# State-space stage of an eight-core kernel: the multiply by C moves from the end of a head's step to right behind the scan

**Trace summary.** How to read it: one execution, slowest core, us unless ns; L and a number is a source line. 1 busy time by engine, 2 the same in 40 slices (tenths; PEclk the granted TensorE clock), 3 DMA queues, 4 the chain that set the end, 5 groups by cost and what they waited for, 6 DMA issues and landing times. The chain is left out here.

```text
span 1043.7 us, 12077 instructions; the slowest of 8 cores (1033.3 to 1043.7 us)
## 1 busy us (share of the span) xinstructions
PE 747.1 (72%) x4382; PEld 290.4 (28%) x4392; DVE 511.4 (49%) x1007; ACT 528.3 (51%) x577; POOL 225.6 (22%) x284
## 2 busy tenths in 40 slices
PE   0424999598999899989802886666448480799897
PEld 0211342133323342323301322222034120343335
DVE  0400345265435644445266479999865070465023
ACT  0013768576697659778501399888404200345410
POOL 0003424352345424544311000000015500000001
PEclk9956999898999989999855879999678755799989
DMA  3511311210121012200022000000002432000000
GB/s 89 153 43 51 89 30 46 83 41 12 20 91 69 1 31 79 81 2 1 1 78 97 1 1 0 1 0 1 0 4 68 123 91 72 6 2 3 1 0 21
DMA packets 44467, 41.23 MB, mean 40 GB/s; under 512 B 18480, under 2 KB 37040, under 8 KB 43988
## 3 DMA queue, kind: packets, MB, share of 16 engines
q1 hardware_dynamic: 44392, 40.29, 12.9%
HBM read 33.01 MB, written 7.27 MB: 39 GB/s over the span
## 5 line engine op out<-in xcount | busy, mean ns | idle before, releaser
L1223 ACT ACTIVATE b_E<-b_psS,itau 128x1024 f32<-128x1024 f32 (+1 forms) x320 | 308.1, 1036 | 117.1 <-PE b_psS L1129 58.9
L1129 PE MATMUL b_psS<-b_Q,b_K 98*128 98x512 f16 (+3 forms) x768 | 176.2, 345 | 43.2 <-issue 19.5
L1253 POOL TENSOR_TENSOR b_E<-b_E,visible 128x256 f32<-128x256 f32 (+1 forms) x160 | 151.8, 963 | 223.5 <-ACT b_E L1223 213.6
L1149 PE MATMUL b_psO<-b_E,b_V 128*9 128x512 f32 (+3 forms) x1408 | 149.9, 500 | 10.3 <-POOL b_E L1253 10.3
L1129 PEld LDWEIGHTS b_psS<-b_Q,b_K 98*128 98x128 f16 x768 | 62.7, 101 | 175.2 <-issue 74.2
L2426 ACT ACTIVATE ao_E<-ao_psS 128x1024 f32<-128x1024 f32 (+2 forms) x48 | 42.3, 882 | 114.1 <-PE ao_psS L2362 114.1
L124 POOL TENSOR_SCALAR p_rstd<-p_stats 128x4 f32<-128x4 f32 (+1 forms) x10 | 2.3, 228 | 411.9 <-DVE p_stats L117 411.9
L2440 DVE TENSOR_REDUCE ao_mx<-ao_psM 128x1 f32<-128x512 f32 (+1 forms) x80 | 54.4, 691 | 71.3 <-PE ao_psM L2374 38.4
L1731 PE MATMUL p_psZ<-Bp,ident_bf 128*128 128x512 bf16 x184 | 58.6, 430 | 41.7 <-DVE p_u L1822 37.1
L1283 DVE COPY b_OT<-b_psO 128x512 f32<-128x512 f32 x32 | 22.0, 686 | 120.2 <-PE b_psO L1149 120.2
L1842 DVE TENSOR_TENSOR_SCAN p_st<-p_st,p_sq 128x1024 f32<-128x1024 f32 x32 | 73.0, 2282 | 1.2 <-ACT p_sq L1783 1.2
(11 more groups left out here) (261 smaller groups left out, 1047.5 us busy)
## 6 DMA issues: line engine op xcount, KB each, us to landing
b_Q<-q SPq DMA_DIRECT2D x36, 256.0 KB
x<-in_x SPq DMA_DIRECT2D x3, 1024.0 KB, 11.4
b_Q<-q SPq DMA_DIRECT2D x24, 128.0 KB
b_K<-k SPq DMA_DIRECT2D x36, 64.0 KB
q<-b_qp SPq DMA_DIRECT2D x16, 128.0 KB
k<-p_k_parts SPq DMA_DIRECT2D x4, 384.0 KB, 3.0
x<-k SPq DMA_DIRECT2D x3, 384.0 KB
v<-p_vx SPq DMA_DIRECT2D x2, 544.0 KB, 3.2
```

The source lines that it names most:

```text
L1129: last = pe.matmul(out[:, h, :], K[g][0:ROWS, 0, kt * P:(kt + 1) * P], Q[g][0:ROWS, h0 + h, qc * CH + q0:(qc + 1) * CH], start=True, stop= ...
L1149: last = pe.matmul(psO[s % 2][row:row + M, q0:CH], v[:, kt, 0, :], e[:, h, :], start=kt == 0, stop=kt == (qc + 1) * TPC - 1)
L1223: act.activation(view(E[t % E_RING], B_JOBS[t]), view(slot(("scores", t)), B_JOBS[t]), ACT.Exp, scale=c.itau[:, 2:3]).then_inc(e_ready, 1)
L1253: last = pool.tensor_tensor(e, e, c.visible[:, :].unsqueeze(1).broadcast_to([P, B_JOBS[t][2], P]), ALU.mult)
```

**Timings so far.**

| | value |
|---|---|
| median of 3 runs (lowest to highest) | 1046.2 us (1045.03 to 1050.2) |
| the profiled execution's own time | 1045.48 us |
| its span, slowest core | 1043.7 us |
| PE busy in the span | 747.1 us (72%) |
| DVE busy in the span | 511.4 us (49%) |
| ACT busy in the span | 528.3 us (51%) |
| L1842 DVE scan, x32 | 73.0 us busy, 2282 ns each, 1.2 us idle before |
| L1822 DVE clamp, x32 | 38.2 us busy, 1194 ns each, 6.6 us idle before |
| L1849 DVE multiply with C, x32 | 38.9 us busy, 1216 ns each, 0.1 us idle before |
| L1779 ACT decays, x32 | 36.7 us busy, 1148 ns each, 15.8 us idle before |

**Computes.**

```python
delta = softplus(delta_bias[..., :, None] + B_ssm[..., None, :])   # b, l, 32 heads, 128 states
def step(hst, d_t):
    hst = exp(d_t * A) * hst + d_t * d_t
    return (hst, hst)
_, hs = scan(step, h0, d_seq)
y = einsum('blhn,bln->blh', hs, C_ssm)
y_full = (y[..., None] + xg * Dp).reshape(b, l, dm) * gate
return y_full @ Wo
```

**Change tried.** In each step of VectorE's loop the multiply with C, with its wait for the scan just issued, moves ahead of the clamp of head q+2 and of the skip-and-gate work. Nothing else differs; the operations, their shapes and their number stay.

```diff
                         dve.tensor_tensor_scan(st[U[q]][:, :], st[U[q]][:, :], sq[q % RQ][:, :], 0.0, ALU.mult, ALU.add).then_inc(scan_ok, 1)
+                        dve.wait_ge(scan_ok, RQ + i + 1)
+                        dve.tensor_tensor(st[U[q]][:, :], st[U[q]][:, :], m["CT"][:, ds(b * S, S)], ALU.mult).then_inc(prod_ok, 1)
                         nxt = ahead(b, q, 2, last)
                         if nxt:
                             step_sizes(*nxt)
                         if q == 17:
                             skip_and_gate(b, 0)
-                        dve.wait_ge(scan_ok, RQ + i + 1)
-                        dve.tensor_tensor(st[U[q]][:, :], st[U[q]][:, :], m["CT"][:, ds(b * S, S)], ALU.mult).then_inc(prod_ok, 1)
                     skip_and_gate(b, 1)
```

**Estimate beforehand.** The prediction took VectorE to bound the stage: a base of 1046.2 us plus 3.5 us for 29 steps longer by 0.12 us gave 1049.7 us. It predicted 1049.5 us, with a range of 1046.3 to 1052.0 us.

**Outcome.** Run time went up by 0.68%.

| | before | changed |
|---|---|---|
| median (lowest to highest), 20 runs each | 1049.74 us (1043.33 to 1081.01) | 1053.74 us (1048.08 to 1077.55) |
| ratio to before, 95% interval | | 1.0068 (1.0043 to 1.0093) |
| the profiled execution's own time | 1045.48 us | 1058.03 us |
| its span, slowest core | 1043.7 us | 1056.2 us |
| first scan to last scan, every core | 139.9 to 140.0 us | 144.1 to 144.2 us |

By this ratio the changed kernel is slower by 0.43 to 0.93%. The ratio leaves out the runs in which half of the chip's cores were slower at a lower granted clock; without the five longest runs of the kernel before (1061.72 to 1081.01 us) and the two longest of the changed one (1065.14 and 1077.55 us), the medians are 1046.3 and 1053.5 us. Over all 20 runs the kernel before took 1049.74 us; its 3 runs known ahead of the prediction had a median of 1046.2 us.

A forecast was written before the change was run, and what follows sets the result against it.

The forecast's parts named there:

- VectorE bounds the stage, so its step decides: In the stage's full steps VectorE is busy 26.00 of 26.00 us, ScalarE 23.13, TensorE 17.68; VectorE's step length counts.
- The step grows by 0.12 us, 3.5 us in all: VectorE's loop: the multiply starts 2.32 us behind its scan; the step goes from 4.45 to 4.57 us, over 29 steps.
- First step and last two free: Stage's ends: the first step waits for ScalarE anyway, the last two heads have no clamp between; no added time.
- The later clamp starts no new wait of VectorE: Full steps: clamp, decays and squares come 1.1 us later; of a 3.4 us margin before the next scan 2.3 us stay.
- the tail is the same as before: End of the stage: the earlier product helps TensorE's sums but sets no end; nothing added to the sum.
- Within 0.5% as the likeliest, at 0.82: Whole kernel's time: chance 0.82 within 0.5%, 0.15 slower by over 0.5%, 0.03 faster by over 0.5%.
- The way to come out not slower: Later stages, 800 to 1043 us: TensorE's granted clock 0.015 above 0.82 gives back 3.3 us, time stays 1046.4 us.

**Why the time went up, and what the prediction had right and wrong.**

The main cause is that the multiply with C now waits on the scan issued just ahead of it. In these kernels VectorE starts an operation that has no wait on the one ahead about 0.08 us before that one's recorded end, and one that waits for it 0.04 us after: the multiply starts 2.32 us behind the scan's start where the clamp had started 2.20 us behind it. So a step grew from 4.448 us (48.93 us for 11 steps) to 4.592 us (55.10 us for 12); 0.12 us of it is the wait, and 0.02 us come from the clamp, which takes 1.21 us in its new place instead of 1.19 us. The step of head 17, with the skip-and-gate work in it, grew as much (7.09 to 7.24 us), and 29 x 0.144 = 4.2 us is what the stage grew by on every core, 140.0 to 144.2 us. With the multiply taken from the head before, everything else in the changed order, the step was 4.45 us again and the kernel's ratio to before 0.9996; with a needless wait put ahead of the clamp as well, the step grew to 4.72 us and the ratio was 1.0088.

- **VectorE bounds the stage, so its step decides: right.** In the changed kernel, too, its scans waited for another engine only at the first two heads, 1.0 us in all. ScalarE waited more (18.5 us instead of 13.0 us for the clamp) and it cost nothing.
- **The step grows by 0.12 us, 3.5 us in all, because the multiply loses its early start: mechanism right, size too small.** The step was summed as 2.32 + 1.14 + 1.11 = 4.57 us. The 1.11 us was the distance from clamp to multiply before; in the new order it is the distance from clamp to scan that counts, and that measured 1.13 us. The step was 4.59 us, 4.2 us in all.
- **First step and last two free: right.** The first step took 4.89 us in both kernels (607.88 to 612.77 and 614.52 to 619.41), set by ScalarE's squares.
- **The later clamp starts no new wait of VectorE: right, though the lateness was put too low.** The clamp starts 3.46 us behind the scan instead of 2.20 us, 1.26 us later and not 1.1 us. ScalarE's squares still end 2.4 us ahead of the scan that needs them (644.58 and 646.96 us on the slowest core). With each multiply moved to the step after, the clamp starts 3.32 us behind the scan and the step is 4.45 us.
- **The predicted time, 1049.5 us, and its range to 1052.0 us: wrong.** The sum was a base of 1046.2 us, 3.5 us for the stage and nothing for the rest of the kernel ("the tail is the same as before"); it gives 1049.7 us, and 1053.74 us was measured. Over all 20 runs two terms were too small: the base, a median of 3 runs, was 1049.74 us, and the stage took 4.2 us more instead of 3.5 us. That these two make up what was missing is partly luck. Without the five longest runs before and the two longest of the changed kernel, the medians are 1046.3 and 1053.5 us: the base then holds, the increase is 7.2 us, and only 4.2 us of it lie in the stage. The other 3 us belong to the rest of the kernel, which the sum had put at nothing; what they come from isn't shown. In either reading the range, which ended 2.3 us above the sum, had no room for 3 us of scatter outside the stage.
- **Within 0.5% as the likeliest, at 0.82: too sure.** The ratio was 1.0068 (1.0043 to 1.0093), that is 7.1 us on 1049.74 us, an outcome that had a chance of 0.15; the steps account for 4.2 us of it. Timed again, the same kernel gave 1.0033 (0.9999 to 1.0068), and the mean over the cores rose by 4.7 us, with a standard error of about 1 us. That agrees with the 4.2 us of the stage and leaves little for anything else. The rest of the first ratio may be scatter or a lower TensorE clock in the later stages; it stays open. Against a clock lowered by the changed order speaks that on cores 0 to 3 the median time behind the last scan was 297.4 us in three sets before and 296.5 us in three changed ones.
- **The way to come out not slower, a better clock for the later stages: didn't happen.** The median time behind the last scan was 296.1 to 297.4 us in three sets of before and 297.9 to 300.6 us in three of the changed kernel.

The Trainium skill, "VectorE: DVE Perf Modes", section "The DRAIN you can't avoid", says that a chain of VectorE copies took as long with a semaphore after each as with one at the end, and its rules for kernel authors advise to save operations, not semaphores. For a wait on the operation right ahead, this case's traces of 128x1024 operations don't agree: 1.26 us from multiply to clamp with the wait, 1.14 us without it. The same section says that an operation that isn't held back starts earlier; the starts 0.08 us ahead of the recorded end agree with that.

The Trainium skill, "Perfetto Trace Analysis", section "DVE / Act Engine Instruction", lets the next operation begin its fetch once the one ahead has left the arithmetic units, while the recorded end and the semaphore come later, with the acknowledged write. The rows agree in direction: starts 0.08 us before the recorded end without a wait, 0.04 us behind it with one.

**What to carry to other kernels.**

On an engine that bounds a stage, keep an independent operation between a producer and its consumer, or take the consumer from the iteration before; here a direct wait cost 0.12 us each time. Read it from the distance of starts, since durations hide it, and take each distance for the pair that will really be neighbours. For an effect of 0.4%, compare the stage inside the traces, where it repeats to 0.1 us, and give a predicted time a range that holds the scatter of the rest: three runs of the kernel before had a median 3.5 us below that of twenty.

**What the runs showed of the hardware that was not expected.**

- A wait on the operation just ahead costs the same 0.12 us behind a scan (2.32 instead of 2.20 us) as behind a multiply (1.26 instead of 1.14 us), whether the data is needed or not.
- The stage repeats within 0.1 us on 24 cores of the kernel before and on 24 of the changed one, while the code behind it took 295.1 to 309.6 us on the eight cores of one execution. A core that took 309.2 us had a granted TensorE clock of 0.76 there, the one that took 295.1 us had 0.81.
- The operation in a given place had a slightly different length: the clamp took 1.19 us behind a scan and 1.21 us behind a multiply, the multiply 1.20 us behind a scan that it didn't wait for and 1.22 us behind one that it did.
